# Gated retention: decay exponents in one matmul per bank, gate columns behind the queries

### What is the reference?

```python
q = rmsnorm(x @ Wq); k = rmsnorm(x @ Wk); v = rmsnorm(x @ Wv); g = x @ Wg
gt = log_sigmoid(x @ Wgt) / 16                  # one log-decay per head and token
# chunked; S_t = exp(gt_t) S_{t-1} + k_t^T v_t, o_t = q_t S_t
bc = cumsum(gt)                                 # along a chunk
A = (q @ k.T) * where(tril, exp(bc[:, None] - bc[None, :]), 0)
o = A @ v + (q * exp(bc)) @ S                   # S from the chunk before
S = exp(bc[-1]) * S + (k * exp(bc[-1] - bc)).T @ v
x = layernorm(x + (silu(g) * rmsnorm(o)) @ Wo)
```

### Which lines change?

The running sums F get three rows of ones (a constant 16 put into `ld` and summed by `upto`, which holds sixteenths). Three DMAs a batch copy the parts of F, 16 rows of 256 each, into three single partitions of `picks`, whose other rows hold minus the head choice. One matmul per bank, F against `picks`, then gives the whole difference. `exponents` of the next batch waits for these DMAs. `split_sums`, which writes F, moves on VectorE from behind `attend(b, 3)` and `copy_state` to in front of `attend(b, 3)`. The projection of 512 columns (queries and keys) becomes one of 272 (queries and gates) and one of 256 (keys), the keys' after `values(b, 0)`; ScalarE's copies and squares are split and reordered accordingly, and VectorE reads the gates from SBUF.

```diff
@@ retention_weights
+    shapes = {"wqzk": [P, KD, 2 * D + RET_H], ..., "picks": [P, RET_H, NT, P]}
@@ sync
+            def place_rows(b):
+                sp.wait_ge(f_ready, b + 1)
+                for i, s in enumerate((0, 2, 3)):
+                    sp.dma_start(picks[32 + i:33 + i].rearrange("o h c i -> o h (c i)"),
+                                 F[32 * s:32 * s + H].rearrange("h c i -> h (c i)")).then_inc(rows_in, 16)
             prefetch(sp)
+            sp.wait_ge(w_loaded, LOADED)
+            place_rows(0)
+            with sp.Fori(1, B) as b:
+                place_rows(b)
@@ gpsimd
             nc.gpsimd.memset(ld[:], 0.0).then_inc(set_ready, 1)
+            nc.gpsimd.memset(ld[0:1, :, 1, 0:3], 16.0).then_inc(set_ready, 1)
@@ tensor
-            def gates(b):
-                for t in range(NT):
-                    for k in range(KD):
-                        last = nc.tensor.matmul(c_z[:, t * H:(t + 1) * H], xT[:, k, t * P:(t + 1) * P], wgt[:, k], ...)
+            def project_qz(b, t):
+                for i in range(KD):
+                    last = nc.tensor.matmul(ps_f[t][:, 0:D + H], xT[:, i, t * P:(t + 1) * P], wqzk[:, i, 0:D + H], ...)
+                last.then_inc(qk_done, 1)
+            def project_k(b, t):
+                pe.wait_ge(qk_raw, b * 4 + t + 1)
+                for i in range(KD):
+                    last = nc.tensor.matmul(ps_f[t][:, 0:D], xT[:, i, t * P:(t + 1) * P], wqzk[:, i, D + H:2 * D + H], ...)
+                last.then_inc(qk_done, 1)
@@ exponents
                     pl = r * HT + bank * 4
-                    nc.tensor.matmul(ps_e[:, bank], F[:, c], nsel[:, pl:pl + 4], start=True, stop=False)
-                    for i in range(4):
-                        last = nc.tensor.matmul(ps_e[:, bank, i * P:(i + 1) * P], sel[:, pl + i], F[:, c], start=False, stop=i == 3)
+                    last = nc.tensor.matmul(ps_e[:, bank], F[:, c], picks[:, pl:pl + 4, c], start=True, stop=True)
@@ tensor body
                 pe.wait_ge(f_ready, b + 1)
+                pe.wait_ge(rows_in, b * 48 + 48)
                 exponents(b, 0)
...
                 exponents(b, 1)
-                    project(nb, 0, wqk, 0, qk_done)
-                    pe.wait_ge(dec_ready, b + 1)
-                    gates(nb)
+                    project_qz(nb, 0)
                 products(b, 1)
-                    project(nb, 1, wqk, 1, qk_done)
+                    project_qz(nb, 1)
                 values(b, 0)
+                    project_k(nb, 0)
                 exponents(b, 2)
+                    project_k(nb, 1)
                     project(nb, 0, wvg, 0, vg_done)
@@ scalar body
-                    copy_qk(nb, 0)
-                    squares_qk(nb, 0)
-                    copy_qk(nb, 1)
+                    copy_qz(nb, 0)
+                    squares(nb, 0, 0)
+                    copy_qz(nb, 1)
+                    copy_k(nb, 0)
                     softplus(nb)
                 exponential(b, 2)
-                    squares_qk(nb, 1)
+                    copy_k(nb, 1)
+                    squares(nb, 0, 1)
+                    squares(nb, 1, 0)
+                    squares(nb, 1, 1)
@@ vector body
                     add_out(b - 1)
+                if nxt:
+                    dve.wait_ge(e_done, b * U + 4)
+                    split_sums(nb)
                 attend(b, 3)
                 copy_state(b)
                 if nxt:
-                    dve.wait_ge(e_done, b * U + 4)
-                    split_sums(nb)
                     dve.wait_ge(av_done, b * U + 4)
                     scale_v(nb)
```

More of the change, by code:

```diff
@@ L904, in retention_positions @@
     return order
-RET_LOADS = 10
+RET_LOADS = 8
 def retention_weights(nc, ctx):
-    shapes = {"wqk": [P, KD, 2 * D], "wvg": [P, KD, 2 * D], "wgt": [P, KD, RET_H], "wo": [P, KD, D], "upto": [P, P],
-              "after": [P, P], "head_mask": [P, 2], "block_mask": [P, P], "sel": [P, RET_H, P], "nsel": [P, RET_H, P]}
-    w = {k: ctx.enter_context(nc.sbuf_tensor("D_" + k, shape, BF16 if k in ("sel", "nsel") else F32)) for k, shape in shapes.items()}
+    shapes = {"wqzk": [P, KD, 2 * D + RET_H], "wvg": [P, KD, 2 * D], "wo": [P, KD, D], "upto": [P, P],
+              "after": [P, P], "head_mask": [P, 2], "block_mask": [P, P], "picks": [P, RET_H, NT, P]}
+    w = {k: ctx.enter_context(nc.sbuf_tensor("D_" + k, shape, BF16 if k == "picks" else F32)) for k, shape in shapes.items()}
     return w, ctx.enter_context(nc.semaphore("D_w_loaded"))
 def load_retention_weights(sp, w, w_loaded, i):
-    for name in ("wqk", "wvg", "wgt", "wo"):
+    for name in ("wqzk", "wvg", "wo"):
         sp.dma_start(w[name][:], i["L1_attn_" + name].rearrange("(k p) n -> p k n", p=P)).then_inc(w_loaded, 16)
-    for name in ("upto", "after", "head_mask", "block_mask", "sel", "nsel"):
+    for name in ("upto", "after", "head_mask", "block_mask", "picks"):
         sp.dma_start(w[name][:], i[name]).then_inc(w_loaded, 16)
@@ L942, in psum @@
             return ctx.enter_context(nc.psum_tensor("D_" + name, shape, F32))
-        wqk, wvg, wgt, wo, upto, after, head_mask, block_mask, sel, nsel = (w[k] for k in (
-            "wqk", "wvg", "wgt", "wo",
+        wqzk, wvg, wo, upto, after, head_mask, block_mask, picks = (w[k] for k in (
+            "wqzk", "wvg", "wo",
             "upto",
@@ L949, in gated_retention @@
             "block_mask",
-            "sel",
-            "nsel"))
+            "picks"))
         st = sb("st", [P, NT, 6])
@@ L962, in gated_retention @@
         xT = sb("xT", [P, KD, T])
-        qk = sb("qk", [P, NT, 2, D])
+        qz = sb("qz", [P, NT, D + H])
+        k = sb("k", [P, NT, D])
         v_raw = sb("v_raw", [P, NT, D])
@@ L1003, in gated_retention, with qk @@
         ps_oT = psum("ps_oT", [P, 2, T])
-        c_bc, c_bcT, c_z = ps_c[:, 0:2 * H], ps_c[:, 64:64 + T], ps_c[:, 384:384 + NT * H]
+        c_bc, c_bcT = ps_c[:, 0:2 * H], ps_c[:, 64:64 + T]
+        z = qz[:, :, D:D + H]
+        def qk(t, w):
+            return k[:, t] if w else qz[:, t, 0:D]
         def sem(name):
@@ L1010, in gated_retention @@
             sem, "set_ready stats seen aggr var_eps rstd_ready xn_ready resid_ready".split())
-        xT_done, qk_done, vg_done, z_done, bc_done, bcT_done, qkT_done, qdT_done = map(
-            sem, "xT_done qk_done vg_done z_done bc_done bcT_done qkT_done qdT_done".split())
+        xT_done, qk_done, vg_done, bc_done, bcT_done, qkT_done, qdT_done = map(
+            sem, "xT_done qk_done vg_done bc_done bcT_done qkT_done qdT_done".split())
         e_done, s_done, st_done, av_done, o_done, yT_done, w_done = map(
@@ L1023, in gated_retention @@
             sem, "msq_ready rms_ready kqd_ready att_ready oms_ready orms_ready".split())
+        rows_in = sem("rows_in")
         block = ctx.enter_context(nc.Block())
@@ L1032, in steps @@
             body(B - 1, prev=True, nxt=False, nxt2=False)
+        LOADED = 16 * RET_LOADS
         @block.sync
         def _(sp):
+            def place_rows(b):
[3 more added lines that the diff above has]
+                                 F[32 * s:32 * s + H].rearrange("h c i -> h (c i)")).then_inc(rows_in, 16)
             prefetch(sp)
-        LOADED = 16 * RET_LOADS
+            sp.wait_ge(w_loaded, LOADED)
+            place_rows(0)
+            with sp.Fori(1, B) as b:
+                place_rows(b)
         @block.gpsimd
@@ L1076, in decayed @@
                     last = nc.gpsimd.tensor_tensor(dst[:].rearrange("p (h d) -> p h d", d=HD),
-                                                   qk[:, c, w].rearrange("p (h d) -> p h d", d=HD),
+                                                   qk(c, w).rearrange("p (h d) -> p h d", d=HD),
                                                    dec[:, n].unsqueeze(2).to_broadcast([P, H, HD]), ALU.mult)
@@ L1115, in _ @@
             nc.gpsimd.memset(ld[:], 0.0).then_inc(set_ready, 1)
+            pool.wait_ge(set_ready, 1)
+            nc.gpsimd.memset(ld[0:1, :, 1, 0:3], 16.0).then_inc(set_ready, 1)
             for b in range(2):
@@ L1137, in project @@
                 last.then_inc(done, 1)
-            def gates(b):
-                for t in range(NT):
-                    for k in range(KD):
-                        last = nc.tensor.matmul(c_z[:, t * H:(t + 1) * H], xT[:, k, t * P:(t + 1) * P], wgt[:, k],
-                                                start=k == 0, stop=k == KD - 1)
-                last.then_inc(z_done, 1)
+            def project_qz(b, t):
+                for i in range(KD):
+                    last = nc.tensor.matmul(ps_f[t][:, 0:D + H], xT[:, i, t * P:(t + 1) * P], wqzk[:, i, 0:D + H], start=i == 0, stop=i == KD - 1)
+                last.then_inc(qk_done, 1)
+            def project_k(b, t):
+                pe.wait_ge(qk_raw, b * 4 + t + 1)
+                for i in range(KD):
+                    last = nc.tensor.matmul(ps_f[t][:, 0:D], xT[:, i, t * P:(t + 1) * P], wqzk[:, i, D + H:2 * D + H], start=i == 0, stop=i == KD - 1)
```

(66 more changed lines are left out.)

### What does the profiler show before the change?

One profiled execution on the slowest core, in us unless ns is written; L12 is line 12 of the kernel. 1 busy time (PEld: TensorE's weight loads), 2 busy tenths in 40 slices (PEclk: granted clock), 3 DMA queues, 4 the chain that ended last, 5 costly groups with the idle time before them and its releaser, 6 DMA issues. The chain is left out here.

```text
span 2354.5 us, 61724 instructions
## 1 busy us (share of the span) xinstructions
PE 2183.7 (93%) x24232; PEld 1572.2 (67%) x24232; DVE 1432.3 (61%) x3269; ACT 1111.8 (47%) x2349; POOL 925.9 (39%) x1315
## 2 busy tenths in 40 slices
PE   8899999999999979799999999999998699669996
PEld 6678888888888855556666666666665577446664
DVE  3388888888888847455555555555555478742221
ACT  2334343434343322376666666666665378512221
POOL 2211111111111100156666666666665377623332
PEclk9999999999999989899999999999999799869998
DMA  7400000000000012200000000000000022413330
GB/s 239 131 2 0 0 0 0 0 0 0 0 0 0 1 28 76 63 1 0 0 0 0 0 0 0 0 0 0 0 0 1 1 87 91 143 51 105 105 107 21
DMA packets 48286, 73.79 MB, mean 31 GB/s; under 512 B 5985, under 2 KB 36790, under 8 KB 48232
## 3 DMA queue, kind: packets, MB, share of 16 engines
q1 hardware_dynamic: 45160, 64.99, 8.5%
q0 software_dynamic: 3072, 8.07, 1.1%
HBM read 52.40 MB, written 20.97 MB: 31 GB/s over the span
## 5 line engine op out<-in xcount | busy, mean ns | idle before, releaser
L1514 DVE TENSOR_TENSOR D_att<-D_ps_s,D_dexp 128x1024 f32<-128x1024 f32 x128 | 156.8, 1225 | 191.9 <-PE D_ps_s L1183 153.5
L1084 POOL TENSOR_SCALAR_AFFINE_SELECT D_att<-D_att 128x1024 f32<-128x1024 f32 x128 | 140.2, 1095 | 263.9 <-DVE D_att L1514 263.9
L425 PE MATMUL B_ps_m<-B_wo,B_oT 128*128 128x256 f32 x1024 | 234.5, 382 | 1.2 <-ACT B_oT L543 1.2
L383 PE MATMUL B_ps_m<-B_xT,B_wq 128*128 128x256 f32 x1024 | 229.2, 382 | 0.8 <-ACT B_xT L530 0.8
L383 PEld LDWEIGHTS B_ps_m<-B_xT,B_wq 128*128 128x128 f32 x1024 | 192.2, 190 | 39.5 <-ACT B_kT_group L519 13.1
L425 PEld LDWEIGHTS B_ps_m<-B_wo,B_oT 128*128 128x128 f32 x1024 | 189.6, 190 | 28.4 <-ACT B_oT L543 1.7
L1092 POOL TENSOR_TENSOR D_orms<-D_oms,D_half 128x32 f32<-128x32 f32 x32 | 174.0, 5437 | 2.7
L600 DVE TENSOR_REDUCE B_mx<-B_ps_s 128x8 f32<-128x616 f32 x128 | 101.7, 794 | 105.6 <-PE B_ps_s L403 105.5
L525 ACT ACTIVATE B_qT<-B_ps_m 128x512 f32<-128x512 f32 x128 | 76.4, 597 | 166.2 <-PE B_ps_m L383 166.2
L1183 PE MATMUL D_ps_s<-D_q2T,D_kT 32*128 32x256 f32 x1024 | 146.7, 402 | 0.0
L1332 ACT ACTIVATE D_dexp<-D_ps_e 128x1024 f32<-128x1024 f32 x128 | 131.7, 1029 | 14.9 <-PE D_ps_e L1175 14.6
(11 more groups left out here) (316 smaller groups left out, 4765.5 us busy)
## 6 DMA issues: line engine op xcount, KB each, us to landing
A_xT<-in_xT SPq DMA_DIRECT2D x16, 512.0 KB, 4.5
res<-in_x SPq DMA_DIRECT2D x16, 512.0 KB, 4.1
x_d<-res SPq DMA_DIRECT2D x8, 1024.0 KB, 4.5
wi<-in_L_ffn_wi SPq DMA_DIRECT2D x8, 1024.0 KB, 5.0
wo<-in_L_ffn_wo SPq DMA_DIRECT2D x8, 1024.0 KB, 7.5
out<-E_fin SPq DMA_DIRECT2D x7, 1024.0 KB, 7.1
C_wgu<-in_L_ffn_gate_up SPq DMA_DIRECT2D x8, 512.0 KB, 3.6
C_wdn<-in_L_ffn_down_proj SPq DMA_DIRECT2D x8, 256.0 KB, 2.8
```

The source lines that it names most:

```text
L383: last = nc.tensor.matmul(ps_m[:, bank, i * T:(i + 1) * T], wq[:, k, m * P:(m + 1) * P], xT[:, k], start=k == 0, stop=k == KD - 1)
L425: last = nc.tensor.matmul(ps_m[:, bank, 0:D], oT[:, q, r, t * P:(t + 1) * P], wo[:, r * Q + q], start=q + r == 0, stop=q + r == Q)
L1084: nc.gpsimd.affine_select(out=att[:, n % 2], in_=att[:, n % 2], compare_op=ALU.is_ge, fill=0.0, base=0, pattern=[[0, HT], [1, P]], channel ...
L1514: nc.vector.tensor_tensor(att[:, n % 2].rearrange("p h i -> p (h i)"), ps_s[:].rearrange("p a n -> p (a n)"), dexp[:, n % 2], ALU.mult).th ...
```

### How fast was the old version?

| | before |
|---|---|
| median of 3 runs | 2355.95 us (2353.84 to 2357.98) |
| profiled execution: time, span | 2356.22 us, 2354.5 us |
| retention, most of it: window 988 to 1822 us | 834.00 us |
| busy in that window: PE, DVE, ACT, POOL | 806.00, 457.33, 549.73, 519.72 us |
| granted TensorE clock in that window | 0.99 of full speed |
| gate matmuls of one batch (8 instructions, 16 columns) | 0.96 us busy |
| output-norm power on POOL, one a batch | 5437 ns |

### What happened to the run time?

The kernel now needs 1.6% more time.

The changed kernel takes 2393.29 us (median of 4 runs, 2391.17 to 2394.07) against 2355.3 us before: 1.0159 times as long, 95% interval 1.0141 to 1.0176, about 38 us slower. The profiled spans are 2389.4 and 2354.5 us, 34.9 us apart. The forecast had the direction, and its range held the time, but its 16 us is less than half of what came.

What follows compares the result with a forecast made beforehand. The prediction took the GpSimd-VectorE ring to bound the kernel alongside TensorE, and alone after the change. Per batch +1.65 - 0.87 - 0.2 = about +0.5 us, times 31 +16 us, gave 2371 us, range 2335 to 2395.

Steps and rivals of the forecast that it cites:

- TensorE would fall out of the limit: TensorE's queue: at most 3.1 us a batch of bank matmuls and most of the gates' 0.96 us removed; the ring stays.
- the ring: GpSimd's norm power, masks, query/key power; VectorE's scaling, output sum, last `attend`; then last mask, values, transposes, next batch's first exponents.
- `split_sums` would enter this chain at 1.65 us: VectorE ahead of the last `attend`: `split_sums` adds about 1.6 to 1.9 us with gaps, the lower end likelier.
- the placing DMAs would be hidden: From F written to next exponents: last `attend`, mask, values and transposes give the DMAs 4.5 us to land.
- +1.65 - 0.87 - 0.2 us: Forecast's sum for one batch on the ring, given as about +0.5 us, times 31 as +16 us.
- GpSimd's wait for the normalized x: Slack in the ring, 0.87 us a batch, that should vanish as ScalarE's softplus and third exponential come earlier.
- the wait for products: VectorE's wait of 0.27 us before the last `attend`, counted as slack in the ring.
- TensorE's wait for the placing DMAs, which nothing hides in the first batch: First batch's exposed DMA: a few us, called within the range.
- The strongest way to the other side: TensorE's queue the real limit, ring with unseen slack: 2 us a batch come through, 64 us, 2292 us; faster 0.27.

### Why the prediction had the direction and missed the size

The main cause of the loss is the new place of `split_sums` on VectorE, ahead of the batch's last `attend`. Moved there alone, in the kernel before, it made the program take 2392.5 us against 2355.2, as slow as the whole change (2393.3). With the whole change kept and `split_sums` moved once more, into the 3.56 us in which VectorE waits for GpSimd's power, the program took 2336.1 us, 19 us less than before. The 38 us are what is left of several parts: the move also hides the placing DMAs, and the rest of the change gives some of the time back.

- That TensorE would fall out of the limit was right. One batch lost 2.0 us of TensorE's busy time (25.63 to 23.61 us) and became 0.7 us longer (26.36 to 27.06 us). A share of 97% busy did not make TensorE the only limit: a chain through GpSimd's powers and masks and VectorE's `attend`, by which one batch follows the other (the ring), was as long as TensorE's queue.
- That `split_sums` would enter this chain at 1.65 us was right: the last `attend` starts 1.69 us behind the start of `split_sums`. The last of its four parts, up to 0.73 us in the kernel before, takes 0.42 us at the new place, where GpSimd is idle.
- That the placing DMAs would be hidden was right in the steady state: the next exponents wait 0.17 us, and not for them. They were hidden because F came early. With `split_sums` put back behind `copy_state` the first matmul that reads what the DMAs bring started 3.1 us behind F, TensorE waited 2.06 us for them in each batch, the granted clock fell to a mean of 0.90, and the program took 2464 us. The move bought the time for the DMAs and paid for it on the ring.
- The step that failed is a term of the sum for one batch, +1.65 - 0.87 - 0.2 us: GpSimd's wait for the normalized x, 0.87 us, was to vanish, since VectorE's `attend` ahead of the norm came earlier. The `attend` did come earlier, but the wait shrank to 0.64 us only, by 0.2 us. The norm now starts 50 ns behind a mask on GpSimd, and the first of its two instructions then takes up to 1192 ns, where before the longest took 412 (tile of the normalized x, kernel before, then after; ns min/median/max):

```profile
L1469 DVE TENSOR_SCALAR D_xn<-res,D_mv,D_rstd x64: 402/407/412, 966.7 to 1770.2; 128x256 f32 x58, 128x256 f32<-128x256 f32 x6
```

```profile
L1507 DVE TENSOR_SCALAR D_xn<-res,D_mv,D_rstd x64: 395/407/1192, 966.4 to 1803.3; 128x256 f32 x58, 128x256 f32<-128x256 f32 x6
```

  In the timeline after, the mask and the pair of instructions:

```profile
1528.40 1.10 POOL L1101 TENSOR_SCALAR_AFFINE_SELECT D_att<-D_att 128x1024 f32<-128x1024 f32 x1
1528.45 1.51 DVE L1507 TENSOR_SCALAR D_xn<-res,D_mv,D_rstd 128x256 f32 x2
```

  The pair takes 1.51 us; before, when it began as the same mask ended, it took 0.73 us. With `split_sums` put back, the norm began at different distances behind this mask, and its length followed. Two batches of that run, 0.58 and 0.97 us behind:

```profile
1121.25 1.10 POOL L1101 TENSOR_SCALAR_AFFINE_SELECT D_att<-D_att 128x1024 f32<-128x1024 f32 x1
1121.83 0.99 DVE L1507 TENSOR_SCALAR D_xn<-res,D_mv,D_rstd 128x256 f32 x2
...
1151.17 1.10 POOL L1101 TENSOR_SCALAR_AFFINE_SELECT D_att<-D_att 128x1024 f32<-128x1024 f32 x1
1152.14 0.73 DVE L1507 TENSOR_SCALAR D_xn<-res,D_mv,D_rstd 128x256 f32 x2
```

  In that run the first instruction took 1184 ns when it began 0.06 us behind the mask's start, 672 at 0.58 us and 404 at 0.97 us; wherever it was lengthened it ended about 1.24 us behind the mask's start, just after the mask. So the mask holds it up, though no run took the mask away. The Trainium skill ("SBUF — State Buffer", "Who interferes with whom") says that VectorE in a two-port mode, which `tensor_scalar` can enter, shares a pair of ports with GpSimd, and that the one that issues second is held until the first is done; the trace agrees in kind, with 0.79 us lost (1192 against a median of 407 ns) of the 1.05 us that the mask still runs by the record, and no row shows in which mode the norm ran.
- That a batch without a fall of the clock came as near to the forecast as 0.70 us against 0.5 is in part luck. The forecast's own terms add up to 0.58. With what was measured for them, 1.69 for `split_sums`, 0.2 for the wait for x and 0.27 for the wait for products, they give 1.2 us. The other half microsecond was saved where the forecast had counted nothing: 0.2 us in VectorE's scaling and output sum, 0.2 us from the last `attend` to the first of the next batch (6.79 to 6.62 us), 0.1 us in GpSimd's small operations. Why these are shorter was not tested. Over 31 batches 0.70 us are 6 us more than 0.5.
- What was left out: the clock, 10 us. `split_sums` also delays `copy_state`, TensorE stands idle for 1.95 us in front of `cross`, and in some batches, mostly every fourth or fifth, the granted clock falls after that, for values and transposes that lie on the ring. Those batches take 1.0 us longer. With matmuls of no use put into the wait the clock stayed at 1.00, all of these batches went, and the profiled span fell by 10.2 us (2389.4 to 2379.2).
- The remaining 24.7 us of the 34.9 us between the spans are mostly 31 batches of 0.70 us, 21.7 us. Some 3 us are left, and they are there by the first batch's last `attend`, which starts at 1015.0 us against 1012.1. Its first exponents came 4.3 us later (987.3 to 991.6 us), and 2.9 us of that is TensorE's wait for the placing DMAs, which nothing hides in the first batch. The forecast had named this and left it out of its sum.

The strongest way to the other side, that the removed matmuls would come through because TensorE was the real limit, was wrong about the limit of this kernel. It was right that the rest of the change is worth something: with `split_sums` off the ring the batch is 25.49 us, 0.87 us shorter than before.

### What carries over to other kernels?

An engine that is 97% busy may share the limit with a chain of other engines; before taking work from it, follow that chain round once, and see what the change puts into it. When an operation must come earlier so that a transfer is hidden, put it where its engine waits for something else, not in front of the work that the next batch hangs on. An idle wait of two microseconds on TensorE that is itself off the critical chain can still cost time, if the clock falls behind it and the work that then runs at the lower clock lies on that chain: here about 1.0 us in each batch in which it fell.

### What I had not expected of the hardware

- Ten useless 128x128 f32 matmuls a batch made the program 12 us faster (2393.3 to 2381.5 us), as they kept the granted clock at 1.00.
- Three DMAs of 8 KB from SBUF to SBUF, from 16 partitions into one each, took 3.1 us from F to the first matmul that read them: 0.589 us of the queue for each issue, one after another, and 1.8 us from an issue to its landing.
